# A two-tap split of the second product, the residual added in one operation, and seven output buffers

## The edit

- Product 2 is split into three parts of two taps over 128 columns: one on the odd values at every second place, two on differences of neighbouring values (`uu`, made by VectorE). `sum_taps` makes the two blocks of weights for it with two more additions, so a crossed block of `Hw` has 12 instead of 10 blocks. ScalarE scales one part, and VectorE adds the other two (`add_parts`).
- The inner width goes from 255 to 256 columns, layer 0 from 258 and 259 to 259 and 260.
- `finish` writes an intermediate, and x is added by one contiguous operation behind it (`add_x`); the last pair adds x first.
- Seven output buffers instead of four; `place_H` stands ahead of the load of x; loads wait for `out_made` instead of `r_made`.
- At the start: four matmuls on zeros (`pe_warm`), the load of mod_w first in the SyncE queue, the biases loaded by ScalarE's queue, and a few operations in another order.

```diff
--- before.py
+++ after.py
@@ -31,10 +31,10 @@
     NR, NF, NH = 3, 5, 7
     EDGE = 3
     XW = L + 6
-    NO, NE = 258, 259
-    NM = 255
-    BASE = 508
-    NX, NO_T, NW = 4, 4, 3
+    NO, NE = 259, 260
+    NM, NQ = 256, 128
+    BASE = 506
+    NX, NO_T, NW = 4, 7, 3
 
     ctx = ExitStack()
     with ctx:
@@ -82,6 +82,7 @@
         w0T = sb("w0T", [P, K, C])
         w2T = sb("w2T", [P, K, C])
         sqrt_warm = sb("sqrt_warm", [P, 1])
+        pe_warm = sb("pe_warm", [P, 256])
 
         y_st = sb("y_st", [P, 6, C])
         z_st = sb("z_st", [P, 3, P])
@@ -103,13 +104,18 @@
 
         u = bufs(sb, "u", 2, [P, 2, 3, 260])
 
+        uu = bufs(sb, "uu", 2, [P, 2, 2, NQ + 1])
+
         A_sb = sb("A_sb", [P, K + 1, C])
         R_sb = bufs(sb, "R_sb", 2, [P, NR, C])
 
 
-        Hw = bufs(sb, "Hw", NW, [P, 2, NH + 3, C])
-        t_sb = bufs(sb, "t_sb", 2, [P, 2, NM])
-        r_sb = bufs(sb, "r_sb", 2, [P, 2, 2, NM])
+
+        Hw = bufs(sb, "Hw", NW, [P, 2, NH + 5, C])
+        t_sb = bufs(sb, "t_sb", 2, [P, 2, NQ])
+        s_sb = bufs(sb, "s_sb", 2, [P, 2, NM])
+        z_sb = bufs(sb, "z_sb", 2, [P, L])
+        r_sb = sb("r_sb", [P, 2, 2, NM])
         ot = bufs(sb, "ot", NO_T, [P, L])
 
         p_m2 = ps("p_m2", [P, 2, 512])
...
@@ -225,25 +236,27 @@
 
         @block.sync
         def _(sp):
+            sp.dma_start(mwn[:], mod_w.rearrange("(t l) c s -> (l c) t s", t=2)).then_inc(mw_loaded, 16)
             sp.dma_start(wn[:], weights.rearrange("l o i k -> o l i k")).then_inc(w_loaded, 16)
-            sp.dma_start(bn[0:LAYERS], mod_b).then_inc(b_loaded, 16)
-            sp.dma_start(bn[LAYERS:2 * LAYERS], biases).then_inc(b_loaded, 16)
 
             def load(p):
                 wait(sp, le_done, p - NX + 1)
-                wait(sp, r_made, p - NX + 1)
+                wait(sp, out_made, p - NX + 1)
                 sp.dma_start(xin[p % NX][:, 1:1 + L], x[2 * p:2 * p + 2].rearrange("a c l -> (a c) l"))\
                     .then_inc(x_loaded[p % NX], 16)
 
             def place_H(p):
                 w = Hw[p % NW]
-                sp.wait_ge(H_sums, p + 1)
+                sp.wait_ge(H_sums, 2 * (p + 1))
                 sp.wait_ge(H_evac, p + 1)
                 sp.dma_start(w[C:P, 1], w[0:C, 0]).then_inc(H_placed[p % NW], 16)
                 sp.dma_start(w[0:C, 1], w[C:P, 0]).then_inc(H_placed[p % NW], 16)
 
             def store(p):
-                sp.wait_ge(out_made, 2 * (p + 1))
+                if p < PAIRS - 1:
+                    sp.wait_ge(out_made, p + 1)
+                else:
+                    sp.wait_ge(z_made, 2 * PAIRS)
                 sp.wait_ge(edge_put, p + 1)
                 sp.dma_start(out[2 * p:2 * p + 2].rearrange("a c l -> (a c) l"), ot[p % NO_T][:])\
                     .then_inc(stored[p % NO_T], 16)
@@ -256,13 +269,13 @@
             sp.dma_start(xe[:, 1, :, 0:7], x[:, :, L - 7:L].rearrange("b c n -> c b n")).then_inc(e_loaded, 16)
             place_H(1)
             for p in range(PAIRS):
+                if p + 2 < PAIRS:
+                    place_H(p + 2)
                 if p + 4 < PAIRS:
                     load(p + 4)
-                if p + 2 < PAIRS:
-                    place_H(p + 2)
                 store(p)
             for s in range(NO_T):
-                sp.wait_ge(stored[s], 16 * (PAIRS // NO_T))
+                sp.wait_ge(stored[s], 16 * len(range(s, PAIRS, NO_T)))
 
         @block.tensor
         def _(pe):
@@ -284,6 +297,11 @@
                 return ins
 
             b_m13 = [p_m13[:, h].rearrange("p a n -> p (a n)") for h in range(2)]
+
+
+            pe.wait_ge(warm_made, 1)
+            for _ in range(4):
+                pe.matmul(p_le[:, 1, 0:256], pe_warm[:, 0:P], pe_warm[:], start=True, stop=True)
 
             pe.wait_ge(ident_made, 1)
             pe.wait_ge(mw_loaded, 16)
@@ -297,15 +315,15 @@
                 ins = pe.matmul(p_le[h * C:(h + 1) * C, 1, 0:2 * LAYERS], bn[:], ident[0:2 * LAYERS, 0:2 * LAYERS],
                                 start=True, stop=True)
             ins.then_inc(put["bias"], 1)
-            pe.wait_ge(w_loaded, 16)
-            taps_transposed(0, b_m13[0], 0).then_inc(put["w0T"], 1)
-
             pe.wait_ge(copied["styleT"], 1)
             for l in range(LAYERS):
                 for h in range(2):
                     ins = pe.matmul(p_m2[h * C:(h + 1) * C, 1, l * B:(l + 1) * B], mwT[:, l], cT[:],
                                     start=True, stop=True, skip_group_check=True)
             ins.then_inc(put["style"], 1)
+
+            pe.wait_ge(w_loaded, 16)
+            taps_transposed(0, b_m13[0], 0).then_inc(put["w0T"], 1)
 
             pe.wait_ge(made["wsum"], 1)
             for l in range(LAYERS):
@@ -349,7 +367,7 @@
             def layer0_even(p):
                 wait(pe, ud_made, p)
                 wait(pe, H_evac, min(p + 1, PAIRS))
-                wait(pe, H_sums, min(p + 1, PAIRS))
+                wait(pe, H_sums, 2 * min(p + 1, PAIRS))
                 layer0(p, p_le, NE, 0, le_done)
 
             def compose_R(p):
@@ -371,7 +389,7 @@
 
             def compose_H(p):
                 wait(pe, H_evac, p)
-                wait(pe, H_sums, p)
+                wait(pe, H_sums, 2 * p)
                 pe.wait_ge(R_evac, 2 * (p + 1))
                 pe.wait_ge(ud_made, max(p, 1))
 
@@ -406,12 +424,25 @@
                 else:
                     pe.wait_ge(H_placed[p % NW], 32 * placed(p))
                 pe.wait_ge(uo_made, p + 1)
-                wait(pe, t_made, p)
-                product(p, lambda h: p_m2[:, h, 0:NM], 1, (7, 8, 9, 0)).then_inc(m2_done, 1)
+                wait(pe, s_made, 2 * p)
+
+                def part(c, blocks, moving):
+                    for k, blk in enumerate(blocks):
+                        for s in range(2):
+                            for h in range(2):
+                                ins = pe.matmul(p_m2[s * C:(s + 1) * C, h, c * NQ:(c + 1) * NQ], tap(p, h, s, blk),
+                                                moving(s, slice(h * C, (h + 1) * C), k), start=(k == 0),
+                                                stop=(k == len(blocks) - 1), skip_group_check=True)
+                    return ins
+
+                part(0, (10, 11), lambda s, rows, k: u[p % 2][rows, s, 1, 2 * k + 1:2 * k + 2 * NQ:2])
+                pe.wait_ge(uu_made, p + 1)
+                part(1, (7, 9), lambda s, rows, k: uu[p % 2][rows, s, 0, k:k + NQ])
+                part(2, (8, 0), lambda s, rows, k: uu[p % 2][rows, s, 1, k:k + NQ]).then_inc(m2_done, 1)
 
             def product_1(p):
                 pe.wait_ge(ud_made, p + 1)
-                wait(pe, out_made, 2 * p)
+                wait(pe, z_made, 2 * p)
                 product(p, lambda h: p_m13[:, h, 0, 0:NM], 0, (6, 4, 2, 0))
 
             def product_3(p):
@@ -510,7 +541,7 @@
                     pe.wait_ge(made["c"], 2)
                 product_1(p)
                 if p < 3:
-                    pe.wait_ge(t_made, p + 1)
+                    pe.wait_ge(s_made, 2 * (p + 1))
                 if p == 0:
                     edge_x0()
                 if p == 1:
@@ -529,7 +560,8 @@
                 act.activation(o, a, ACT.Copy).then_inc(signal, 1)
 
             act.dma_start(cn[:], cond).then_inc(cond_loaded, 16)
-            act.dma_start(mwn[:], mod_w.rearrange("(t l) c s -> (l c) t s", t=2)).then_inc(mw_loaded, 16)
+            act.dma_start(bn[0:LAYERS], mod_b).then_inc(b_loaded, 16)
+            act.dma_start(bn[LAYERS:2 * LAYERS], biases).then_inc(b_loaded, 16)
             act.wait_ge(padded, 1)
             act.activation(sqrt_warm[:], xin[0][:, 0:1], ACT.Sqrt)
 
@@ -575,8 +607,8 @@
 
             def scale_2(p):
                 act.wait_ge(m2_done, p + 1)
-                wait(act, r_made, p - 1)
-                act.activation(t_sb[p % 2][:], p_m2[:, :, 0:NM], ACT.Identity, scale=pcol(W_D3, p), bias=pcol(W_C, p))\
+                wait(act, s_made, 2 * (p - 1))
+                act.activation(t_sb[p % 2][:], p_m2[:, :, 0:NQ], ACT.Identity, scale=pcol(W_D3, p), bias=pcol(W_C, p))\
                    .then_inc(t_made, 1)
 
             act.wait_ge(copied["w0T"], 1)
@@ -603,7 +635,7 @@
             act.wait_ge(made["a0"], 1)
             evac_H(0)
             evac_R(1)
-            act.wait_ge(H_sums, 1)
+            act.wait_ge(H_sums, 2)
             act.activation(Hw[0][0:C, 1], Hw[0][C:P, 0], ACT.Copy).then_inc(H_crossed, 1)
             make_A(2)
             act.wait_ge(put["oT"], 1)
@@ -655,6 +687,7 @@
             def stt(o, a, s1, b, op0, op1, name=None):
                 step(dve.scalar_tensor_tensor(out=o, in0=a, scalar=s1, in1=b, op0=op0, op1=op1), name)
 
+            dve.memset(pe_warm[:], 0.0).then_inc(warm_made, 1)
             for b in range(NX):
                 dve.memset(xin[b][:, 0:1], 0.0)
                 dve.memset(xin[b][:, 1 + L:XW], 0.0).then_inc(padded, 1)
@@ -671,10 +704,10 @@
 
             dve.wait_ge(w_loaded, 16)
```

(90 more changed lines are left out.)

## The program it belongs to

```python
TYPES = ('same', 'upsample', 'same', 'downsample')

def _layer(x, style, w, b, mw, mb, typ):
    s = style @ mw.T + mb
    weight = SCALE * w * s[:, None, :, None]
    demod = lax.rsqrt(jnp.sum(weight * weight, axis=(2, 3)) + EPS)
    weight = weight * demod[:, :, None, None]
    if typ == 'same':
        out = jax.vmap(_conv_same)(x, weight) + b[None, :, None]
    elif typ == 'upsample':
        out = jax.vmap(_conv_up)(x, weight.transpose(0, 2, 1, 3)) + b[None, :, None]
        out = _blur(out, 2.0 * blur_k, (1, 1))
    elif typ == 'downsample':
        xb = _blur(x, blur_k, (2, 2))
        out = jax.vmap(_conv_down)(xb, weight) + b[None, :, None]
    return out

out = x                                  # x: (32, 64, 1024), float32
for i, typ in enumerate(TYPES):
    out = _layer(out, style, weights[i], biases[i], mod_w[i], mod_b[i], typ)
return x + out
```

## Baseline

| what | value |
|---|---|
| time, median of 3 runs | 191.43 us (189.14 to 193.66) |
| profiled execution, its own time and span | 191.74 us, span 189.5 us |
| mean granted clock | 0.976 |
| busy, of the span | PE 175.1 us (92%), DVE 108.0 us (57%), ACT 59.4 us (31%) |
| chain that ended last | PE 92%, issue 3%, DMA 2% |
| one pair, 109.50 to 119.00 us | PE 9.50 of 9.50 us, DVE 5.46 us, ACT 3.20 us |
| TensorE's first work | 4.67 us, after a wait for the load of mod_w |
| layer 0 of pair 0, odd half, 24 instructions | starts at 9.52, the even half at 12.16 |
| layer 0 of a later pair, odd half, 24 instructions | weight loads start at 104.24, the even half's at 105.59 |
| VectorE, one operation | 1032 elements from PSUM 1.23 us; add_x, 1020 elements, 2.00 us; sum of 192 elements 0.36 us |

### Profiler output for the unedited kernel

One profiled execution on the slowest core, in us unless ns is written; L12 is line 12 of the kernel. 1 busy time (PEld: TensorE's weight loads), 2 busy tenths in 40 slices (PEclk: granted clock), 3 DMA queues, 4 the chain that ended last, 5 costly groups with the idle time before them and its releaser, 6 DMA issues.

```text
span 189.5 us, 7352 instructions
## 1 busy us (share of the span) xinstructions
PE 175.1 (92%) x3303; PEld 156.9 (83%) x3303; DVE 108.0 (57%) x183; ACT 59.4 (31%) x126; POOL 24.1 (13%) x47
## 2 busy tenths in 40 slices
PE   0999999999998099999999999999999999999990
PEld 0898879777675078898989999999999999999970
DVE  7577357867576104656464747464655556464672
ACT  3524623331133013242515142423333333322110
POOL 6004007500001003000300030203020002000000
PEclk9999999999999859999999999999999999999997
DMA  3950021310006953526271627162617272322322
GB/s 102 389 52 5 0 73 41 117 28 3 0 5 192 346 157 111 183 73 213 62 243 35 207 82 236 42 195 101 220 71 209 88 192 105 68 116 63 125 111 111
DMA packets 11775, 22.62 MB, mean 119 GB/s; under 512 B 5184, under 2 KB 5728, under 8 KB 11744
## 3 DMA queue, kind: packets, MB, share of 16 engines
q1 hardware_dynamic: 11424, 22.01, 37.5%
q10 hardware_dynamic: 320, 0.15, 0.3%
HBM read 8.85 MB, written 8.39 MB: 91 GB/s over the span
## 4 chain that ended last, share of the span: by engine, by line
PE 92%; issue 3%; DMA 2%; DVE 0%; DVEq 0%; ACTq 0%
PE p_m L397 42%; PE p_lo L336 13%; PE p_le L336 12%; PE p_le L380 12%; PE p_lo L367 5%; DMA mwn<-in_L_cond_mod_w_dram 2%; PE p_le L384 1%; PE p_m L281 1%; PE p_m L481 1%; PE p_m L474 1%; PE p_m L272 1%; PE p_m L306 1%; PE p_m L464 0%; PE p_m L317 0%; PE p_m L446 0%
## 5 line engine op out<-in xcount | busy, mean ns | idle before, releaser
L397 PE MATMUL p_m<-u,Hw 64*64 64x255 f32 x1408 | 95.5, 383 | 5.1 <-issue 5.1
L397 PEld LDWEIGHTS p_m<-u,Hw 64*64 64x64 f32 x1408 | 74.3, 135 | 11.4 <-issue 6.5
L714 DVE TENSOR_TENSOR r_sb<-xin,t_sb 128x1020 f32<-128x1020 f32 x16 | 32.0, 2000 | 27.5 <-ACT t_sb L579 27.5
L336 PE MATMUL p_lo<-xin,w0s 64*64 64x258 f32 x384 | 30.6, 405 | 0.0
L696 DVE TENSOR_TENSOR u<-p_le,u 128x1032 f32<-128x1032 f32 x16 | 19.7, 1233 | 17.8 <-PE p_le L336 17.8
L380 PE MATMUL p_le<-R_sb,F_st 64*64 64x192 f32 x320 | 29.6, 323 | 0.0
L336 PE MATMUL p_le<-xin,w0s 64*64 64x259 f32 x384 | 29.4, 395 | 0.1
L380 PEld LDWEIGHTS p_le<-R_sb,F_st 64*64 64x64 f32 x320 | 25.7, 133 | 1.1 <-issue 0.4
L224 POOL COPY ot<-oep 128x6 f32<-128x6 f32 x16 | 12.0, 763 | 112.5 <-DMA out_dram<-ot 91.2
L579 ACT ACTIVATE t_sb<-p_m,pvec 128x510 f32<-128x510 f32 x16 | 12.5, 780 | 43.9 <-PE p_m L397 43.9
L336 PEld LDWEIGHTS p_le<-xin,w0s 64*64 64x64 f32 x384 | 21.5, 135 | 3.3 <-issue 0.8
(11 more groups left out here) (109 smaller groups left out, 81.8 us busy)
## 6 DMA issues: line engine op xcount, KB each, us to landing
xin<-in_x_dram SPq DMA_DIRECT2D x16, 512.0 KB, 3.9
out_dram<-ot SPq DMA_DIRECT2D x16, 512.0 KB, 3.3
Hw<-Hw SPq DMA_DIRECT2D x30, 160.0 KB, 2.7
wn<-in_L_cond_weights_dram SPq DMA_DIRECT2D x1, 192.0 KB, 3.6
mwn<-in_L_cond_mod_w_dram ACTq DMA_DIRECT2D x1, 128.0 KB, 3.4
xe<-in_x_dram SPq DMA_DIRECT2D x2, 56.0 KB, 8.2
cn<-in_cond_dram ACTq DMA_DIRECT2D x1, 16.0 KB, 1.7
bn<-in_L_cond_mod_b_dram SPq DMA_DIRECT2D x1, 1.0 KB
```

The costliest lines, as they stand in the source:

```text
L336: ins = pe.matmul(bank[h * C:(h + 1) * C, s, 0:n], w0s[p % 2][rows, k, :], xin[p % NX][rows, i0:i0 + 2 * n - 1:2], start=(k == 0), stop=(k ...
L397: ins = pe.matmul(bank(h)[s * C:(s + 1) * C], tap(p, h, s, blk), u[p % 2][h * C:(h + 1) * C, s, j, k:k + NM], start=(k == 0), stop=(k == l ...
L714: dve.tensor_tensor(r_sb[p % 2][:].rearrange("p h a m -> p h m a"), xs, t_sb[p % 2][:].unsqueeze(3).to_broadcast([P, 2, NM, 2]), ALU.add). ...
```

## On the chip

The kernel now needs 5.2% less time.

The changed kernel takes 181.5 us (median of 4 runs, 180.58 to 181.69) against 191.55 us before (189.14 to 193.66). The ratio is 0.948, 95% interval 0.944 to 0.953: it is faster by 10 us. The profiled execution took 181.34 us, its span is 179.2 us and the mean granted clock 0.980.

What follows compares the result with a forecast made beforehand. TensorE, never idle in the steady part, was taken to set the time through its own queue. Sum: 191.4 - 4 (product) - 5.5 (idle stretch and clock) - 1 (start) + 0.9 (counter-terms) = 181.8 us; predicted 182 us, range 178 to 187.

Steps and rivals of the forecast that it cites:

- two large terms: Shorter second product in every pair, 4 us saved; shorter idle time and no clock fall at the fourth pair, about 5.5 us.
- term for the start: Start of the kernel: modulation weights first in their queue and warming matmuls helping the first layer, 1 us gained in all.
- gain per pair: Second product, steady pairs: 6 x 128 columns instead of 4 x 255 save 0.26 us per pair, 4 us over sixteen.
- the 32 ns: Second product: 48 instructions at the next stage's 32 ns each take 1.53 us instead of 1.81 us.
- strongest case against: Second product: 128-column instructions paced at 57 ns, 0.9 us more per pair, idle time kept, 205 us; slower overall given 0.04.
- single idle stretch: Before the fourth pair's second product: idle 5.09 us falls to 1 to 2, clock fall avoided (2.4 us), together about 5.5 us.
- counter-terms: Losses of 0.9 us: 0.5 us for two sums before the even half, 0.4 us for the last pair's longer VectorE chain.
- two sums ahead of the even half: First layer's even half: two more sums, 0.35 us, nearly use up the gap before its bank is overwritten; 0.5 us lost over the run.
- longer VectorE chain at the end: End of the kernel: the last pair ends on a longer VectorE chain, 0.4 us lost.

## Review

### Why the prediction held, and where two of its steps missed

The forecast was 182 us (178 to 187), and 181.5 us was measured. The two large terms had the right sign but were too small, 4 instead of 5.4 us and 5.5 instead of 6.5 us; the term for the start was forecast as 1 us gained and measured as 1 us lost. That these misses cancel to within half a microsecond is luck.

**Main cause.** Two things make the kernel faster. First, the second product streams 768 columns per pair instead of 1020; with it made whole again and all else as changed, the kernel took 188.1 us instead of 181.5, and a pair 9.71 us instead of 9.32. Second, the copy that crosses the composed weights stands ahead of the load of x on its queue; with that order put back the kernel took 187.0 us instead of 181.5, and TensorE stood idle for 5.32 us instead of 1.11 us before the fourth pair's second product, with its clock at 0.50 instead of 1.00 behind it.

**The gain per pair: right in kind, too small.** The prediction took 32 ns for each of the 48 shorter matmul instructions and came to 0.26 us per pair, 4 us in all. Measured were 0.36 us, over fifteen distances 5.4 us, and 0.39 us against the whole product at the same widths. (A pair of the kernel before takes 9.68 us by its marks and not 9.5 us; that figure was the length of the window looked at, and no term rests on it.) The failed step is the 32 ns. It was read from the following stage, 0.76 us for 24 instructions, as the distance between the first loads of that stage and the next. Such a distance also holds the last instruction of each quarter from the stage before. In the kernel before these streamed 255 columns. In the three kernels with 255, 128 and 64 columns in the second product, the untouched following stage measured 0.77, 0.62 and 0.56 us, so 0.15 to 0.21 us of its 0.77 us belonged to its neighbour. With the second product's instructions cut to 64 columns, which left half of that product out, the pair fell to 8.69 us: 0.63 us for 384 columns, 1.64 ns each. By that figure 252 fewer columns, less the thirteen added elsewhere, give 0.39 us, and 0.36 us was measured; against the whole product at the same widths 256 fewer give 0.42 us, and 0.39 us was measured. So the sixteen further instructions and the wait for two more sums cost about 0.03 us per pair together. The pace is set by columns down to 64, not by instructions.

The Trainium skill, "TensorE: Matmul & The Clock Gate", section "Wait — 56ns, not 53.3ns?", says that the distance from one matmul's start to the next never falls below about 25 ns. Read over all four quarters, this would make 48 instructions take at least 1.2 us; here they took 0.82 us, so for the four tiles together the measurement decides. Read for each quarter alone (one start in about 68 ns), the trace doesn't contradict it.

**The strongest case against didn't arise.** It had each 128-column instruction take the 57 ns of a 255-column one and the kernel end at 205 us. Product 2 took 1.41 us instead of 1.72 us, so half as many columns per instruction, with one and a half times the instructions, cost less time and not more.

**The single idle stretch: right in kind, 1 us too small.** The prediction had the crossed weights arrive earlier once their copy stood ahead of the load of x, and expected 1 to 2 us of idle time instead of 5.09 us and no fall of the clock, together 5.5 us. The trace shows 1.11 us and a clock of 1.00 behind it. In the spans, the two distances around this place fell by 6.1 and 1.15 us; less 0.36 us each for the shorter product, this leaves 6.5 us: 4.0 of them are idle time, and the 2.5 left are put down to the clock, for which the prediction had 2.4. In the medians, putting the order back costs 5.5 us. The chain is seen in the landings: before, the load of x was issued at 58.0 and landed at 63.6, and the second crossing copy, issued behind it at 59.3, landed at 66.1; TensorE went on at 66.14. In the changed kernel the copy landed at 62.4, the load behind it at 64.8, and TensorE went on at 62.48.

The prediction named the store and the load ahead of the copy, but not how long the store held them. The sums that the copy waits for had ended at 46.5 us, and SyncE's queue stood for 20.5 us at the first store, which waited for the edge columns; in the changed kernel they had ended at 47.5 us, and the queue stood for 18.0 us. By its own waits the copy could have been issued 12 and 11 us sooner. That the idle time left would go if the copy stood ahead of that store too is an inference that no run tests.

The Trainium skill, "DMA: Bandwidth & Descriptors", section "Queues, rings and completion order", says that each DMA engine takes the descriptors of one issuing queue in their order, though a later one may finish its write first. The trace agrees in both kernels: of the load and the copy the one issued first landed first, and the copy became 3.7 us earlier at the landing though only 0.4 us earlier at the issue.

**That the order is worth the same everywhere: not so.** Put into the kernel before by itself, the new order brought only 2.7 us (187.9 us against 190.6 us). Its trace shows 2.29 us of idle time and no fall of the clock, and against the profiled execution before, the two distances around the fourth pair fell by 5.3 us. Part of the rest lies in the executions compared: of eleven of the kernel before, five had a mean clock of 0.975 to 0.977 and took 191.1 us, six had 0.991 and took 190.0 us, so the profile before showed the dearer of two cases; and with the new order only the profiled one of four had a mean clock of 1.00. Why the idle time left is 2.3 us with the whole product, with four buffers or seven, and 1.1 to 1.9 us with the split one stays open. The traces show where it arises: with the whole product the second copy landed 4.7 and 4.8 us after its issue, with the split one, though a fifth larger, after 3.2 to 3.7 us. The runs separate the order and the split, but not what their meeting adds.

**The start: wrong sign, cause in part open.** The prediction counted 1 us gained from the earlier load and the warming matmuls; the first scaled second product came 1.0 us later (29.50 against 28.49 us). The earlier load did its part: without the zeros the real work began at 3.13 us instead of 4.67 us. But the four matmuls on zeros keep TensorE busy until about 4.9 us, and the clock that they raise doesn't last. It fell at 8.3 us and stood at 0.50 until 15.1 us, and the even half of the first layer took 2.6 us instead of the 1.9 us of the kernel before. With the zeros taken out the same mark came at 27.79 us, 1.7 us sooner: the first layer began 0.6 us earlier (9.13 against 9.75 us), and its even half took 1.6 us. The 0.6 us goes with the later start of the real work. The other 1.0 us can't be laid to the zeros by these traces, because the start varies by itself: the kernel before and the one with only its queue order changed have the same start without zeros, and the even half took 1.9 and 2.6 us, the marks being 28.49 and 29.22 us. Four traces with the zeros and the changed start have the mark at 29.10 to 29.83 us. So a gain of 1 us is out, and the zeros bring none that can be seen; the time without them, 180.4 us, can't be told from 181.5 us.

**The counter-terms: right.** Half a microsecond was counted for the two sums ahead of the even half. They do end at 97.96 and its loads begin at 98.12 with its first matmul, with no lead left; but the pair is only 0.03 us longer than the columns alone explain (9.71 - 0.42 = 9.29 against 9.32 us), under half a microsecond over the run. The longer VectorE chain at the end was put at 0.4 us, and the last stretch grew by 0.5 us (7.6 to 8.1 us). VectorE's work was put at 6.6 us per pair and measured 6.4 us, and apart from those two sums it held nobody up in the steady part.

In all: +1.0 at the start, -5.4 for the shorter product, -6.5 at the fourth pair, +0.5 at the end make -10.4 us; the spans differ by 10.3 us.

### What to carry to other kernels

Count the columns first: on four 64 x 64 tiles, one and a half times the matmuls at half the width cost next to nothing by themselves, and the time fell with the sum of the columns, here down to 64 columns each. A stage's pace read from first start to first start holds the last instructions of its neighbour; compare two kernels, or a long stretch, before a figure per instruction goes into a sum. One long idle stretch with "issue" as its releaser is worth as much as a saving in every pair: look for the DMA that landed at its end, and at what stands ahead of that DMA on its queue, a store that waits for something else included.

### What the hardware showed that was not expected

- 48 matmul instructions with 64 columns each started within 0.82 us on four tiles, 17 ns apart on average, each with its own weight load.
- A clock raised early by matmuls on zeros fell again at 8.3 us, though TensorE had been idle for less than 1 us in all between 5 and 9 us, and came back at 15.1 us. Why it fell there isn't shown by these runs.
- The time at which the first layer gets from half to full pace varies between executions with the same start: its even half, 24 instructions, took 1.9 us in the kernel before and 2.6 us with only the queue order changed, both without zeros; 2.6 us behind the zeros, and 1.6 us in the changed kernel without them. In the kernel before the profile's clock reads 1.00 there from the start, while 24 matmul instructions took 2.64 us (9.52 to 12.16) that later took 1.38 us (104.35 to 105.73): ahead of the first fall the pace of the instructions tells more than the clock row.
